# Summing the remaining fields' rows by gathers that add, in a logic tower kernel

**Trace summary.** How to read it: one execution, slowest core, us unless ns; L and a number is a source line. 1 busy time by engine, 2 the same in 40 slices (tenths; PEclk the granted TensorE clock), 3 DMA queues, 4 the chain that set the end, 5 groups by cost and what they waited for, 6 DMA issues and landing times.

```text
span 544.3 us, 6047 instructions
## 1 busy us (share of the span) xinstructions
PE 528.2 (97%) x2354; PEld 435.7 (80%) x2354; DVE 389.0 (71%) x364; ACT 233.6 (43%) x252; POOL 238.9 (44%) x191
## 2 busy tenths in 40 slices
PE   6799999999999999999999999898999999999997
PEld 6588888888888888888888888776888888888885
DVE  5476888785878797846867983698786985754742
ACT  2344756654557543535355444222322633222422
POOL 5228708148425885581644505787757220000000
PEclk9799999999999999999999999999999999999999
DMA  7967958468395886675644435488888796132200
GB/s 230 369 106 134 214 187 210 121 120 178 129 291 171 192 177 137 138 146 89 185 134 156 140 118 193 169 288 315 308 322 337 269 215 188 77 117 77 79 0 0
DMA packets 37983, 95.62 MB, mean 176 GB/s; under 512 B 4470, under 2 KB 5110, under 8 KB 37954
## 3 DMA queue, kind: packets, MB, share of 16 engines
q0 software_dynamic: 20416, 54.74, 39.3%
q1 hardware_dynamic: 17250, 40.40, 21.6%
q10 hardware_dynamic: 288, 0.09, 0.1%
HBM read 93.12 MB, written 2.10 MB: 175 GB/s over the span
## 4 chain that ended last, share of the span: by engine, by line
PE 88%; DVE 4%; DMA 3%; POOL 3%; issue 2%; ACT 0%; SPq 0%; DVEq 0%
PE mm L485 29%; PE mm L486 29%; PE mm L487 29%; POOL nat L401 2%; DMA fld<-table,field_rows_i 1%; DMA w_ring<-Wn 1%; POOL fld L401 1%; DVE w_lo L813 1%; DMA nat<-table,quarter_rows 1%; PE mm L496 1%; DVE fld L974 0%; DVE fld L872 0%; DVE acc L967 0%; PE mm L630 0%; DVE x_lo L824 0%
## 5 line engine op out<-in xcount | busy, mean ns | idle before, releaser
L485 PE MATMUL mm<-x_hi,w_hi 128*128 128x512 f32 x744 | 291.3, 392 | 7.9 <-DVE w_lo L813 4.6
L486 PE MATMUL mm<-x_lo,w_hi 128*128 128x512 f32 x744 | 290.5, 390 | 0.0
L487 PE MATMUL mm<-x_hi,w_lo 128*128 128x512 f32 x744 | 290.5, 390 | 0.0
L485 PEld LDWEIGHTS mm<-x_hi,w_hi 128*128 128x128 f32 x744 | 140.3, 189 | 39.0 <-DVE w_lo L813 5.8
L487 PEld LDWEIGHTS mm<-x_hi,w_lo 128*128 128x128 f32 x744 | 140.2, 188 | 29.4
L486 PEld LDWEIGHTS mm<-x_lo,w_hi 128*128 128x128 f32 x744 | 140.3, 189 | 28.9
L401 POOL DMA_INDIRECT nat<-table,quarter_rows x96 | 129.0, 1344 | 61.2 <-DVE fld L872 34.5
L650 ACT ACTIVATE w_hi<-w_ring 128x1024 fp32r<-128x1024 f32 x69 | 73.2, 1063 | 190.2 <-PE mm L487 187.0
L813 DVE TENSOR_TENSOR w_lo<-w_ring,w_hi 128x1024 fp32r<-128x1024 f32 x69 | 84.0, 1218 | 60.9 <-ACT w_hi L650 60.8
L401 POOL DMA_INDIRECT fld<-table,field_rows_i x32 | 49.8, 1557 | 39.9 <-PE mm L487 19.5
L872 DVE STREAM_TRANSPOSE fld<-nat 128x1024 f32<-128x1024 f32 x24 | 51.7, 2155 | 9.1 <-DMA nat<-table,quarter_rows 9.1
(11 more groups left out here) (111 smaller groups left out, 280.7 us busy)
## 6 DMA issues: line engine op xcount, KB each, us to landing
w_ring<-Wa SPq DMA_DIRECT2D x24, 512.0 KB, 3.8
w_ring<-Wo SPq DMA_DIRECT2D x24, 512.0 KB, 3.8
w_ring<-Wn SPq DMA_DIRECT2D x16, 512.0 KB, 4.5
w_sum<-Wn POOLq DMA_DIRECT2D x12, 512.0 KB, 5.8
w_sum<-Wa POOLq DMA_DIRECT2D x12, 512.0 KB, 5.9
w_ring<-Wt SPq DMA_DIRECT2D x5, 512.0 KB, 3.3
w_sum<-Wn SPq DMA_DIRECT2D x4, 512.0 KB, 7.6
w_ring<-Wn POOLq DMA_DIRECT2D x4, 512.0 KB, 8.6
```

Of the source, the lines that this page charges most:

```text
L485: pe.matmul(bank, wh, xh, start=first, stop=False, skip_group_check=True)
L486: pe.matmul(bank, wh, xl, start=False, stop=False, skip_group_check=True)
L487: return pe.matmul(bank, wl, xh, start=False, stop=last, skip_group_check=True)
```

**Timings so far.**

| what | value |
|---|---|
| runs | 547.51 us median, 544.17 to 548.06 |
| profiled execution | 546.1 us, its span 544.3 us |
| PE busy | 528.2 us (97%) |
| DVE, ACT, POOL busy | 389.0, 233.6, 238.9 us |
| DMA | 95.62 MB, mean 176 GB/s |
| L978 multiply and add, 128x1024, 28 times | 35.4 us, 1285 ns each |
| L813 w_lo and L650 w_hi, 128x1024 | 1218 and 1063 ns each |
| set-up operations of VectorE on 8 columns (L904 to L910) | 0.15 to 0.17 us each |
| first matmul of a product (L485) | starts at 19.99 us |

**Reference program.**

```python
e = jnp.stack([tbl_0[ids[:, 0]], ..., tbl_7[ids[:, 7]]], axis=1)          # 512 x 8 x 1024
x_not = jnp.take(e, not_idx, axis=1)                                      # not_idx [2, 3]
t = jnp.tanh(jax.nn.relu(x_not @ Wn1 + bn1) @ Wn2 + bn2)
iv = e.at[:, not_idx, :].set(t)
def pair_fuse(pairs, W1, b1, W2, b2):
    v = jnp.concatenate([jnp.take(iv, pairs[:, 0], axis=1), jnp.take(iv, pairs[:, 1], axis=1)], axis=-1)
    return jax.nn.relu(v @ W1 + b1) @ W2 + b2
and_out = pair_fuse(and_pairs, Wa1, ba1, Wa2, ba2)                        # [[0, 1], [2, 3]]
or_out = pair_fuse(or_pairs, Wo1, bo1, Wo2, bo2)                          # [[4, 5]]
sum_res = and_out.sum(axis=1) + or_out.sum(axis=1) + jnp.einsum('bfh,f->bh', iv, remaining)
h = jnp.concatenate([sum_res / count, dense_ctx], axis=1)
h = jnp.maximum(h @ W_top1 + b_top1, 0.0)
h = jnp.maximum(h @ W_top2 + b_top2, 0.0)
return h @ W_top3
```

**Patch.** The gathers for the remaining fields carry an add and write one tile `rem_sum`, one batch tile after the other. Fields that do not remain read a row of zeros that is appended to the table. Gather steps are placed at blocks 7 to 50. Each batch tile's sum is stored to DRAM, read back at the end of AND and turned in OR straight into the base of z, to which MIX adds the NOT fields. The quarter gathers of the last fields move up. The dense features of the top layer take a place in the weight ring in place of tiles of their own.

```diff
-    turn_at = dict(zip((..., 44, 48, 50, 52, 54, 56, 58, 60, 62),
+    turn_at = dict(zip((..., 44, 48, 50, 51, 53, 54, 56, 57, 59),
-    REM_FIRST = 58
-    N_REM = NF * BT
+    ZERO_ROW = table.shape[0] - 1
+    REM_STEPS = NF + 1
+    rem_at = {7 + n * 5 // 4: n for n in range(BT * REM_STEPS)}
+    REM_TURN = (60, 62, 64, 66)
...
-            def rem_gather(f, bt):
-                if f:
-                    pool.wait_ge(rem_used, (f - 1) * BT + bt + 1)
-                gather(rem_rows[:, bt, :], table, field_rows_i[:, bt, f:f + 1], rem_in[bt])
+            def rem_do(n):
+                bt, f = divmod(n, REM_STEPS)
+                index = field_rows_i[:, bt, f:f + 1] if f < NF else None
+                if f == 0:
+                    if bt:
+                        pool.wait_ge(rem_stored, 16 * bt)
+                    gather(rem_sum[:, :], table, index, rem_in)
+                    return
+                pool.wait_ge(rem_in, 16 * (bt * NF + f))
+                if f < NF:
+                    pool.indirect_dma_start(rem_sum[:, :], None, table, bass.IndirectOffsetOnAxis(ap=index, axis=0),
+                                            compute_op=ALU.add).then_inc(rem_in, 16)
+                else:
+                    pool.dma_start(rem_dram[:, bt, :], rem_sum[:, :]).then_inc(rem_stored, 16)
...
             for t in range(W_OR):
...
+                if t == min(rem_at):
+                    pool.wait_ge(rows_ready, 3)
+                if t in rem_at:
+                    rem_do(rem_at[t])
...
+            pool.wait_ge(used, pair(AND, 6, 3) + 1)
+            pool.wait_ge(rem_stored, 16 * BT)
+            for i in range(Q):
+                pool.dma_start(rem_nat ..., rem_dram ...).then_inc(rem_back, 16)
...
-            split_w(W_TOP1 + 1)
             for j in range(4):
                 split_z(j)
+            split_w(W_TOP1 + 1)
...
+            step(dve.tensor_scalar(rem_rows_f, ids_f, float(-ZERO_ROW), None, ALU.add))
...
+            link(dve.tensor_tensor(rem_rows_f, rem_rows_f, rem_e[:, :].unsqueeze(1).to_broadcast([P, BT, NF]), ALU.mult))
+            dve.tensor_scalar(field_rows_i[:, :, :], rem_rows_f, float(ZERO_ROW), None, ALU.add).then_inc(rows_ready, 1)
...
-            def rem_add(r):
-                f, bt = divmod(r, BT)
-                dve.wait_ge(rem_in[bt], 16 * (f + 1))
...
-                dve.scalar_tensor_tensor(rem_sum[:, bt, :], rem_rows[:, bt, :], rem_e[:, f:f + 1],
-                                         rem_sum[:, bt, :], ALU.mult, ALU.add).then_inc(rem_used, 1)
...
+            def add_to_base(m):
+                if m == 0:
+                    dve.wait_ge(rem_turned, BT)
+                t0, t1, base = (flat(fld[:, j, 2 * m:2 * m + 2, :]) for j in (0, 1, 4))
+                dve.scalar_tensor_tensor(base, t0, rem_t[:, 0:1], base, ALU.mult, ALU.add).then_inc(base_step, 1)
+                dve.wait_ge(base_step, m + 1)
+                dve.scalar_tensor_tensor(base, t1, rem_t[:, 1:2], base, ALU.mult, ALU.add).then_inc(base_made, 1)
...
-                if t >= REM_FIRST:
-                    rem_add(2 * (t - REM_FIRST))
-                    rem_add(2 * (t - REM_FIRST) + 1)
+                if t in REM_TURN:
+                    turn_rem(REM_TURN.index(t))
...
+            dve.wait_ge(w_hi_ready, W_TAIL + 1)
+            dve.tensor_tensor(tail_x[LO_X, :], dense_raw[LO_X, :], tail_x[LO_X, :].bitcast(F32), ALU.subtract)
+            dve.tensor_tensor(tail_w[LO_W, :], dense_w_raw[LO_W, :], tail_w[LO_W, :].bitcast(F32),
+                              ALU.subtract).then_inc(w_ready, 1)
             split_w(W_TOP1)
-            split_w(W_TOP1 + 1)
...
-        "table": np.concatenate(tables)...
+        "table": np.concatenate(tables + [np.zeros_like(tbl_0[:1])])...
```

More of the change, by code:

```diff
@@ L59, in logic_tower @@
     W_MIX = W_OR + 2 * KT
-    W_TOP1 = W_MIX + 2 * KT
+    W_TAIL = W_MIX + 2 * KT
+    W_TOP1 = W_TAIL + 1
     W_TOP2 = W_TOP1 + KT // 2
@@ L100, in logic_tower @@
     for t in range(N_W):
-        if t >= W_OR or product_of(t)[1] not in CHAIN:
+        if t != W_TAIL and (t >= W_OR or product_of(t)[1] not in CHAIN):
             plain[t] = len(plain)
@@ L130, in logic_tower @@
     TURNED = {s: BT * (n + 1) for n, s in enumerate(SLOT_ORDER)}
-    turn_at = dict(zip((5, 8, 11, 14, 17, 20, 23, 26, 28, 30, 31, 33, 35, 38, 41, 44, 48, 50, 52, 54, 56, 58, 60, 62),
+    turn_at = dict(zip((5, 8, 11, 14, 17, 20, 23, 26, 28, 30, 31, 33, 35, 38, 41, 44, 48, 50, 51, 53, 54, 56, 57, 59),
                        range(len(UNITS))))
-    REM_FIRST = 58
-    N_REM = NF * BT
+    ZERO_ROW = table.shape[0] - 1
+    REM_STEPS = NF + 1
+    rem_at = {7 + n * 5 // 4: n for n in range(BT * REM_STEPS)}
+    REM_TURN = (60, 62, 64, 66)
     with ExitStack() as ctx:
@@ L153, in logic_tower @@
         nat = sb("nat", [P, 2, H], F32)
-        tail_x = sb("tail_x", [P, B], F32R)
-        tail_w = sb("tail_w", [P, T1], F32R)
+        rem_sum = sb("rem_sum", [P, H], F32)
         ident = sb("ident", [P, P], F32)
@@ L170, in logic_tower @@
         rows_nat = fld[:, 2:4, :, :].rearrange("p r k b -> p (r k b)").rearrange("p (u h) -> p u h", h=H)
-        rem_rows = flat(fld[:, 2, :, :]).rearrange("p (t h) -> p t h", t=BT)
-        rem_sum = flat(fld[:, 4, :, :]).rearrange("p (t h) -> p t h", t=BT)
-        z_base = fld[:, 0, :, :]
+        rem_nat = flat(fld[:, 2, :, :]).rearrange("p (t h) -> p t h", t=BT)
+        rem_base = fld[:, 4, :, :]
+        z_base = rem_base
         top_out = fld[:, 3, 0:M2, :]
@@ L176, in logic_tower @@
         dense_raw = nat[:, 0, 0:B]
-        dense_w_raw = nat[:, 1, 0:T1]
+        dense_w_raw = nat[:, 0, B:2 * B]
+        tail_x = w_hi[:, W_TAIL % RING, 0:B]
+        tail_w = w_hi[:, W_TAIL % RING, B:2 * B]
         LO_X, LO_W = slice(R, 2 * R), slice(2 * R, 3 * R)
@@ L192, in logic_tower @@
         first_f = ints_f[:, N_SLOTS:N_SLOTS + NF]
+        rem_rows_f = scratch(BT * NF).rearrange("p (t f) -> p t f", f=NF)
         ids_f = ints_f[:, N_SLOTS + NF:N_INTS].rearrange("p (t f) -> p t f", f=NF)
@@ L224, in logic_tower @@
         nat_in = [sem(f"nat_in{n}") for n in range(2)]
-        rem_in = [sem(f"rem_in{n}") for n in range(BT)]
+        rem_in = sem("rem_in")
         plain_in = [sem(f"plain_in{q}") for q in range(RING)]
@@ L256, in logic_tower @@
         z_ready = sem("z_ready")
-        rem_used = sem("rem_used")
         rem_stored = sem("rem_stored")
@@ L260, in logic_tower @@
         rem_turned = sem("rem_turned")
-        rem_mixed = sem("rem_mixed")
-        mix_step = sem("mix_step")
-        not_mixed = sem("not_mixed")
+        base_step = sem("base_step")
+        base_made = sem("base_made")
         tail_filled = sem("tail_filled")
-        tail_hi = sem("tail_hi")
-        tail_ready = sem("tail_ready")
         top_done = sem("top_done")
@@ L439, in _ @@
                 add_to_chain(NOT1, 1, p)
-            pool.wait_ge(rows_ready, 3)
+            pool.wait_ge(rows_ready, 2)
             for t in range(W_OR):
@@ L450, in _ @@
                     gather_quarters(turn_at[t + 2])
[L451 to L454, removed]
+                if t == min(rem_at):
+                    pool.wait_ge(rows_ready, 3)
+                if t in rem_at:
+                    rem_do(rem_at[t])
+            for t in range(W_OR, W_OR + KT):
                 if t + 2 in turn_at:
                     gather_quarters(turn_at[t + 2])
-                if t >= REM_FIRST:
[L458 to L462, removed]
+            pool.wait_ge(used, pair(AND, 6, 3) + 1)
+            pool.wait_ge(rem_stored, 16 * BT)
+            for i in range(Q):
+                pool.dma_start(
+                    rem_nat[i * R:(i + 1) * R, :, :].rearrange("r t (g c) -> r t g c", g=Q),
+                    rem_dram[:, :, i * (H // Q):(i + 1) * (H // Q)].rearrange("(g r) t c -> r t g c", g=Q),
+                ).then_inc(rem_back, 16)
             pool.wait_ge(turned, len(UNITS))
@@ L469, in _ @@
                 pool.dma_start(dense_w_raw[at:at + ND + 1, :], Wt1[H:H + ND + 1, :]).then_inc(dense_in, 16)
[L470 to L478, removed]
         @block.tensor
@@ L594, in top1 @@
                              False, last)
-            pe.wait_ge(tail_ready, 2)
+            pe.wait_ge(w_ready, W_TAIL + 1)
             for j in range(KT - 2):
@@ L604, in _ @@
                                         stop=False, skip_group_check=True)
-                        if m == 0:
+                        if m in (0, M1 - 1):
                             ins.then_inc(used, 1)
@@ L767, in _ @@
                                    ACT.Copy).then_inc(x_hi_ready, 1)
[L768 to L771, removed]
             def split_z(j):
@@ L777, in split_z @@
                                scale=one_by_count[:, 0:1]).then_inc(z_hi, 1)
+            act.wait_ge(dense_in, 6 * 16)
+            act.wait_ge(used, W_TAIL - RING + 1)
+            act.activation(w_hi[:, W_TAIL % RING, :], nat[:, 0, :], ACT.Copy).then_inc(w_hi_ready, 1)
```

(11 more changed lines are left out.)

**Predicted.** TensorE was taken to bound the kernel, busy for 97% of the span. 547.5 - 4.6 (OR waits) + 0.3 (set-up) = 543.2 us, with a little friction 543.5 us; range 540.5 to 555 us.

**Outcome.** Change in run time: +8.5%.

The kernel got slower: 594.3 us median (592.31 to 595.74) against 547.78 us, ratio 1.0848 (95% interval 1.0807 to 1.0888), 46.5 us more. The profiled execution has a span of 591.6 us against 544.3 us.

The account below looks back on a forecast made before the run.

Parts of the forecast that it names:

- The gain: In OR, TensorE's three waits for a late w_lo, 4.6 us in all, go as VectorE loses row operations and gather waits.
- The set-up: Ahead of the first x_lo, two more small dependent VectorE operations at 0.17 us each, less a cast: about 0.3 us lost.
- The dense features' place in the weight ring: First two top weights are ready later, but their splits (1.06 and 1.22 us) fit into the last MIX block, about 5.4 us.
- The price of the add: On q0, 32 adding transfers cost about 2.5 to 3.2 us each if the 72 plain ones cost 1.5 to 1.9 us.
- the DMA engines would touch their limit: Gathers and DRAM transfers need 85 to 105 us within 44 weight blocks, 0.35 to 0.43 atop shares of 0.74, 0.64, 0.75.
- the three-deep weight ring and the early chain adds: Expected to carry most of the DMA backlog, since all of it eases late in AND; no time charged in the sum.
- The other side: Saturated DMA engines or held GpSimd queue delay weights and quarter rows in NOT2 and early AND: 10 to 12 us lost, 554 us.

**Why the prediction was wrong.**

The kernel took 594.3 us where 543.5 us were forecast and 547.8 us measured before. The main cause: the 28 gathers that add into one tile must each wait for the landing of the one before, 6.6 us on the median and up to 11.2 us, and they wait in GpSimd's queue, ahead of the adding weight loads and quarter gathers that TensorE lives on. GpSimd stood 82.1 us in waits for landings of this tile's gathers. With two tiles filled in turn, which leaves all gathers and bytes and takes these waits down to 9.2 us, the kernel took 552.3 us in place of 594.3 us. The second cause is the add: with plain gathers in its place, which leave the sum out, it took 572.7 us into one tile and 540.9 us into two.

- **The gain** was said to be 4.6 us, TensorE's waits for a late w_lo in OR. This was right, and rather small: with the adding gathers left out and the rest of the change kept, TensorE was busy for 95.0 of the 95 us from 330 to 425 us (90.2 us before), and the kernel took 539.9 us against 547.4 us. The two profiled executions differ by 6.2 us, 4.8 of it in OR. Another 1.3 us is more TensorE work done within the first 40 us, which the forecast did not have and which no run explains.
- **The set-up** was said to cost 0.3 us. The first product starts at 20.39 us after the change, 19.99 us before: 0.4 us. In other kernels with the same set-up it was 0.3 to 0.7 us.
- **The dense features' place in the weight ring** was said to cost nothing. The kernel at 539.9 us has them there, and TensorE has no gap from 40 to 530 us.
- **The price of the add** was put at 2.5 to 3.2 us of all DMA engines for an adding transfer of 512 KB, from the queues' rows (its own division gives 2.4 to 3.3 us). Measured: 2.7 to 2.9 us against 1.4 to 1.8 us for a plain gather. The forecast that the DMA engines would touch their limit came true as well: with two tiles their share was 0.98 and 0.97 from 100 to 250 us. The add cost 11.5 us there (552.3 against 540.9 us), but the runs do not separate DMA time from GpSimd's longer issues (266.0 against 240.0 us busy).
- **The step that failed** is "I expect the three-deep weight ring and the early chain adds to carry most of the backlog". The sum of the forecast put this backlog at nothing. It did so although its own shares, 0.64 to 0.75 plus 0.35 to 0.43, already came to 0.99 to 1.18 of the DMA engines, and it counted the DMA engines' time and not GpSimd's. In GpSimd's queue, which works in order, a step costs its issue and its wait. 28 steps of 1.94 us (54.2 us) and waits of 82.1 us were put on an engine that was busy for 129.6 of 242 us. 129.6 + 54.2 + 82.1 is 266 us, over the 242 us even before the gaps between its instructions. So the adding weight loads fell behind: the ninth went out 14.5 us later than before, and TensorE stood idle for 9.01 us. A deeper ring was not tried. The DMA issues of the kernel before gave warning, in the row below (32 times, us from issue to landing): the plain gathers took 6.8 us to land, and the plan gave each step 6.8 us, with all other work of the queue to be done in between.

```profile
fld<-table,field_rows_i POOLq DMA_INDIRECT x32, 6.8
```

- **The other side was named, but too low.** The prediction spoke of "saturate the DMA engines or hold GpSimd's in-order queue" and gave 10 to 12 us of lost TensorE time, for 554 us. The mechanism was right, but the two were priced as one. 11.5 us is what the add cost once the waits were gone; that 552.3 us is so near 554 us is partly luck, as this was the time of another kernel. The waits in the queue came on top with 42.0 us. Late work also brought gaps after which TensorE's granted clock was at 1.2 GHz (0.50 for 3 us after the longest of them): its busy time rose by 12.4 us, which no term had.
- **The range**, 540.5 to 555 us, had room for a loss of 12 us and none for the 42.0 us of the waits.

That the row of zeros, read by all partitions in 24 of the 32 gathers, makes them slow is unlikely: when every field gathered its own rows they landed in 6.7 us (6.4 us with the row of zeros) and the kernel was no faster, 603.9 us in one run. Not tried: how far the remaining cost with two tiles would go with fewer gathers, such as only those of fields that remain.

**What to carry to other kernels.**

An accumulation by DMA into one tile is a chain of landings. Count landing times number of steps, and ask in whose queue the waits stand: if that engine also feeds the bottleneck, rotate over two or more tiles, so that each wait is for the transfer before the last (82.1 us of waits became 9.2 us here). Add up an in-order queue as issue plus wait for every stage before moving work to it; a low busy share is no sign of room, as GpSimd's was 61% (182.8 of 298.9 us) while its queue was full. The Trainium skill has a rule of this kind in DMA: Bandwidth & Descriptors, section "Rules for kernel authors": to overlap DMA with compute, issue the DMA early and wait on its semaphore late. This kernel agrees: the same gathers with the wait one step later took 552.3 us in place of 594.3 us.

**What the runs showed of the hardware.**

- A gather that adds took 2.7 to 2.9 us of all 16 DMA engines for 512 KB, a plain one 1.4 to 1.8 us. GpSimd took 1.94 us on the mean to issue one that adds (28 of them) and 1.30 us for a plain one into the same tile (32 of them). The median landing of the tile's transfers was 6.4 us, with plain gathers 5.4 us.
- 128 partitions that gather one and the same row landed no later than with rows of their own: 6.4 against 6.7 us, one execution of each.
- Where the DMA load rose, landings grew: a weight block that adds took 5.8 us to land before and 8.5 us after (NOT stages, median of 12), at DMA shares of 0.74 and 0.64 before and 0.86 and 0.77 after (40 to 100 and 100 to 175 us).
- After a gap of 9.01 us TensorE's granted clock was 0.50 for 3 us (matmuls 0.43 us apart) and then 1.00 (0.23 us apart).
